# A recommender tower's head on blocks of 128 samples, with the packed interactions as matmul weights

**Profile.** How to read it: one execution, slowest core, us unless ns; L and a number is a source line. 1 busy time by engine, 2 the same in 40 slices (tenths; PEclk the granted TensorE clock), 3 DMA queues, 4 the chain that set the end, 5 groups by cost and what they waited for, 6 DMA issues and landing times.

```text
span 615.7 us, 17512 instructions
## 1 busy us (share of the span) xinstructions
PE 528.4 (86%) x7251; PEld 401.1 (65%) x7251; DVE 370.2 (60%) x583; ACT 286.6 (47%) x632; POOL 404.2 (66%) x420
## 2 busy tenths in 40 slices
PE   1778688696989999699889996999979898997787
PEld 1646454574867777476767784878667686775575
DVE  6627765688486657566656666566756576665020
ACT  1234654564454545454535554355545463553312
POOL 5777777777777777777777777777777777600000
PEclk9999989888899999999979999899989998999989
DMA  7412211521152114411161115211521126101300
GB/s 225 155 27 61 62 29 27 117 67 25 28 119 68 29 28 92 95 28 27 30 155 30 28 29 143 42 26 30 116 69 28 30 41 144 25 3 36 96 0 1
DMA packets 62332, 37.06 MB, mean 60 GB/s; under 512 B 46129, under 2 KB 54193, under 8 KB 62001
## 3 DMA queue, kind: packets, MB, share of 16 engines
q1 hardware_dynamic: 48658, 22.30, 13.6%
q0 software_dynamic: 13312, 13.66, 12.3%
q10 hardware_dynamic: 288, 0.01, 0.0%
HBM read 27.01 MB, written 8.92 MB: 58 GB/s over the span
## 4 chain that ended last, share of the span: by engine, by line
POOL 63%; issue 20%; PE 11%; DVE 3%; ACT 2%; DMA 1%; ACTq 0%
POOL rows L393 63%; PE head_ps L513 4%; PE head_ps L522 2%; PE head_ps L488 2%; PE u_ps L445 1%; PE z_ps L473 1%; PE y_ps L462 1%; DVE items L882 1%; DVE y_sum L875 1%; DVE o_mem L901 1%; ACT y_sq L689 1%; PE head_ps L529 0%; DMA rows<-in_table,idx_all 0%; PE y_ps L459 0%; ACT head_mem L737 0%
## 5 line engine op out<-in xcount | busy, mean ns | idle before, releaser
L393 POOL DMA_INDIRECT rows<-in_table,idx_all x416 | 404.0, 971 | 131.3 <-issue 126.5
L875 DVE TENSOR_REDUCE y_sum<-y_sq 128x32 f32<-128x1024 f32 x64 | 77.6, 1212 | 25.6 <-ACT y_sq L689 24.7
L445 PE MATMUL u_ps<-pat,rows_n 128*64 128x192 f32 (+4 forms) x1024 | 87.7, 318 | 0.0
L413 PEld LDWEIGHTS front_ps<-eye_sb,rows 128*128 128x128 f32 x208 | 23.3, 149 | 93.7 <-DMA rows<-in_table,idx_all 67.4
L445 PEld LDWEIGHTS u_ps<-pat,rows_n 128*64 128x64 f32 x1024 | 74.5, 146 | 12.7 <-issue 11.5
L882 DVE TENSOR_TENSOR items<-y_ps,y_inv 128x1024 f32<-128x1024 f32 x64 | 78.4, 1225 | 2.6
L701 ACT ACTIVATE pair_mem<-z_ps 128x272 f32<-128x272 f32 x64 | 40.8, 637 | 79.3 <-PE z_ps L473 78.9
L413 PE MATMUL front_ps<-eye_sb,rows 128*128 128x128 f32 x208 | 39.6, 307 | 41.4 <-DMA rows<-in_table,idx_all 40.4
L689 ACT ACTIVATE y_sq<-y_ps 128x1024 f32<-128x1024 f32 x64 | 65.4, 1021 | 20.9 <-PE y_ps L462 20.5
L462 PE MATMUL y_ps<-u_sb,ws_g 64*128 64x512 f32 x256 | 68.0, 608 | 0.0
L473 PEld LDWEIGHTS z_ps<-items 128*32 128x32 f32 x4096 | 47.5, 111 | 29.3 <-DVE items L882 18.5
(11 more groups left out here) (121 smaller groups left out, 730.6 us busy)
## 6 DMA issues: line engine op xcount, KB each, us to landing
spill<-pair_mem SPq DMA_DIRECT2D x32, 272.0 KB
rows<-in_table,idx_all POOLq DMA_INDIRECT x416
dense_mem<-in_dense SPq DMA_DIRECT2D x4, 512.0 KB, 4.5
dense_mem<-in_dense SPq DMA_DIRECT2D x8, 256.0 KB, 3.5
packed<-spill SPq DMA_DIRECT2D x32, 60.0 KB
head_mem<-in_wl SPq DMA_DIRECT2D x1, 1280.0 KB
w_sb<-in_w SPq DMA_DIRECT2D x1, 1280.0 KB
packed<-spill SPq DMA_DIRECT2D x8, 108.0 KB
```

Of the source, the lines that this page charges most:

```text
L393: pool.indirect_dma_start(rows[h][:, t, :], None, table, bass.IndirectOffsetOnAxis(ap=idx_all[:, at:at + 1], axis=0)).then_inc(gathered[h] ...
L413: ins = nc.tensor.transpose(front_ps[:, m * P:(m + 1) * P], src, eye_sb[:])
L445: ins = nc.tensor.matmul(u_ps[64 * x:64 * x + 64, par, (lo - b0) * PROJ:(hi - b0) * PROJ], rows_n[:, ch * CHUNK_TILES + t, :], pat[:, t, l ...
L875: V.tensor_reduce(out=y_sum[:], in_=y_sq[:], axis=AX, op=ALU.add).then_inc(y_summed, 1)
```

**Starting point.**

- median of 3 runs: 618.44 us (617.9 to 619.15)
- profiled execution: 617.64 us, its span 615.7 us
- TensorE matmul (PE) busy: 528.4 us, 86% of the span
- TensorE weight load (PEld) busy: 401.1 us, 65%
- VectorE (DVE) busy: 370.2 us, 60%
- ScalarE (ACT) busy: 286.6 us, 47%
- GpSimd (POOL) busy: 404.2 us, 66%
- chain of waits that ended last: GpSimd 63%, issue 20%, PE 11%, DVE 3%, ACT 2%, DMA 1%
- granted TensorE clock, mean: 0.963 of full speed

**Computes.**

```python
x = layer_norm(dense @ Wd.T, gd, bd)                      # (B, 128)
y = layer_norm(einsum('bnd,ed->bne', e, Ws), gs, bs)      # e: (B, 26, 64) rows of 26 tables by ids
y = layer_norm(einsum('bne,pn->bep', y, Wsi), gsi, bsi)   # (B, 128, 32)
T = concatenate([x[:, None, :], swapaxes(y, 1, 2)], 1)    # (B, 33, 128)
Z = einsum('bnd,bmd->bnm', T, T)                          # pairwise products
out = layer_norm(Z[:, tril_i, tril_j] @ Wl.T, gl, bl)     # 528 -> 512
z = out * (arange(512) < 384)
h = relu(concatenate([z, dense], 1) @ W_top1 + b_top1)    # 768 -> 512
h = relu(h @ W_top2 + b_top2)                             # 512 -> 256
return h @ W_top3                                         # 256 -> 1
```

**Patch.** The spill, the packing and the whole head work on blocks of 128 samples (four units) in place of 256. The packed data of a block are now the weights of o's matmuls and Wl streams through in rows of 512, so o has samples on partitions and its 512 outputs along the row, in one PSUM bank. One ScalarE instruction squares o and adds up each row (`accum_out`); the root, the reciprocal and the scaling work with one value per partition. Three transposes then turn the 384 outputs in use back for h1. h1, h2 and the last row run on 128 columns. u_ps has one PSUM bank where it had two, since the head takes three. The packing takes 13 transfers a block where it took 19 a pass, as the short strips are joined four to one (`CORNERS`). The one-time preparation of the weights, not shown, moves from slots 0 to 12 to slots 0 to 8 of the first units.

```diff
 PIECES = []
 for p0, q0, nq, step0, row0 in STRIPS:
     done = 0
+    if step0 == LAST:
+        continue
     for n in CUTS.get(PROJ - p0, (PROJ - p0,)):
         PIECES.append((p0 + done, n, q0, nq, step0, row0 + done))
         done += n
-PACK_DMAS = len(PIECES) + 2
+CORNERS = [(25, 24, 7, 65), (29, 28, 3, 97)]
+PACK_DMAS = len(PIECES) + len(CORNERS) + 2
+HALF = BODY // 2
+BLK_SLOTS = HALF // UNIT
+O_FIRST = 9
 
 
...
         sel_mem = sb("sel_mem", [P, 4, STEPS, PROJ])
         selp_sb, selq_sb, sel_a, sel_b = [sel_mem[:, n] for n in range(4)]
         cs_sb = lines
-        o_mem = sb("o_mem", [P, 2, BODY])
-        o_std, o_inv = o_mem[:, 0], o_mem[:, 1]
-        x_rows = o_mem[:].rearrange("p h n -> p (h n)")
-        head_mem = sb("head_mem", [P, (O_CH + 2 * Z_CH + 4 + H2_CH) * BODY])
-        head_rows = head_mem[:].rearrange("p (c n) -> p c n", n=BODY)
+        x_rows_mem = sb("x_rows_mem", [P, X_CHUNK])
+        x_rows = x_rows_mem[:]
+        o_var = sb("o_var", [P, 1])
+        o_std = sb("o_std", [P, 1])
+        o_inv = sb("o_inv", [P, 1])
+        head_mem = sb("head_mem", [P, STEPS * MAXD])
         at = 0
         head_parts = []
         for n in (O_CH, Z_CH, Z_CH, 4, H2_CH):
-            head_parts.append(head_rows[:, at:at + n, :])
+            head_parts.append(head_mem[:, at * HALF:(at + n) * HALF])
             at += n
-        o_sq, o_sb, z_sb, h1_sb, h2_sb = head_parts
+        o_sq, o_sb = head_parts[0:2]
+        z_sb, h1_sb, h2_sb = [t.rearrange("p (c n) -> p c n", n=HALF) for t in head_parts[2:5]]
 
         wl_sb = head_mem[:, 0:STEPS * MAXD].rearrange("p (s o) -> p s o", s=STEPS)
         gl_sb = sb("gl_sb", [P, Z_CH])
...
 
 
         front_ps = ps("front_ps", [P, 512])
-        u_ps = ps("u_ps", [P, 2, 512])
+        u_ps = ps("u_ps", [P, 512])
         y_ps = ps("y_ps", [P, 2, 512])
         z_ps = ps("z_ps", [P, 512])
-        head_ps = ps("head_ps", [P, 4, BODY])
+        head_ps = ps("head_ps", [P, 3, 512])
+        o_ps = head_ps[:, 2, :]
 
...
 
 
 
-        x_slots = {0: 1, 3: 2, 8: 3}
+        x_slots = {0: 1, 3: 2, 6: 3}
         halves = [slice(0, STEPS // 2), slice(STEPS // 2, STEPS)]
 
         def prepares(i):
             return isinstance(i, int) and i < 2
 
-        def place(c):
-
-            return 2 * (c % 2) + c // 2
+        def h1_place(c):
+
+            return head_ps[:, c % 2, (c // 2) * HALF:(c // 2 + 1) * HALF]
+
+        def h2_place(c):
+
+            return head_ps[:, c % 2, 2 * HALF:3 * HALF]
+
+        yo_place = o_ps[0:1, 3 * HALF:4 * HALF]
+
+        def of_block(t, o):
+
+            return t.rearrange("p (j h n) -> p h j n", j=4, h=2)[:, o % 2]
+
+        def by_group(t):
+
+            return t.rearrange("p (j n) -> p j n", j=4)
 
         def head_slots(i, per_slot, s):
 
-            for back, step in per_slot.get(s, ()):
-                j = i - back
-                if not isinstance(j, int) or 0 <= j < PASSES:
-                    step(j)
-
-        def head_rest(steps):
-
-            for j in (PASSES - 2, PASSES - 1):
-                for i in (PASSES, PASSES + 1):
-                    for s in range(SLOTS):
-                        for per_slot in steps(j % 2):
-                            for back, step in per_slot.get(s, ()):
-                                if i - back == j:
-                                    step(j)
+            for back, step in per_slot.get(s % BLK_SLOTS, ()):
+                o = s // BLK_SLOTS - back
+                if not isinstance(i, int) or 0 <= 2 * i + o < BLOCKS:
+                    step(i, o)
+
+        def head_rest(early, late):
+
+            first = PASSES * SLOTS
+            for group in (range(BLOCKS - 1), range(BLOCKS - 1, BLOCKS)):
+                for t in range(first, first + 3 * BLK_SLOTS):
+                    for per_slot in (early, late):
+                        for back, step in per_slot.get(t % BLK_SLOTS, ()):
+                            k = t // BLK_SLOTS - back
+                            if k in group:
+                                step(k // 2, k % 2)
 
 
...
-            def repack(i, par):
-
-                if at_start(i):
-                    sp.wait_ge(x_pe, X_CHUNKS)
-                sp.wait_ge(pairs_done, 8 * i + 8)
-                load(head_in[par], dense_sb[par], dense[:, :, bass.ds(i * BODY, BODY)])
-                wait(sp, packed_low, 3 * i)
+            def repack(k):
+
+                sp.wait_ge(pairs_done, 4 * k + 4)
+                wait(sp, packed_low, 2 * k)
+                room = spill[k % 2, :, :, 0:HALF]
                 for j in range(4):
-                    sp.dma_start(spill[par, :, :, 64 * j:64 * j + 64].rearrange("q p n -> p q n"),
-                                 pairs[par][32 * j:32 * j + 32]).then_inc(spilled, 16)
-                sp.wait_ge(spilled, 64 * i + 64)
+                    sp.dma_start(room[:, :, UNIT * j:UNIT * j + UNIT].rearrange("q p n -> p q n"),
+                                 pairs[k % 2][32 * j:32 * j + 32]).then_inc(spilled, 16)
+                sp.wait_ge(spilled, 64 * k + 64)
                 for p0, n, q0, nq, step0, row0 in PIECES:
                     sp.dma_start(packed[row0:row0 + n, step0:step0 + nq, :],
-                                 spill[par, 1 + q0:1 + q0 + nq, p0:p0 + n].rearrange("q p n -> p q n")
+                                 room[1 + q0:1 + q0 + nq, p0:p0 + n].rearrange("q p n -> p q n")
                                  ).then_inc(repacked, 16)
+                for p0, q0, n, row0 in CORNERS:
+                    sp.dma_start(packed[row0:row0 + 4 * n, LAST, :],
+                                 room[1 + q0:5 + q0, p0:p0 + n, :]).then_inc(repacked, 16)
                 for row0, q in ((0, 0), (PROJ, ITEMS - 1)):
-                    sp.dma_start(packed[row0:row0 + PROJ, LAST, :], spill[par, q]).then_inc(repacked, 16)
+                    sp.dma_start(packed[row0:row0 + PROJ, LAST, :], room[q]).then_inc(repacked, 16)
+                wait(sp, h1_done, 4 * k - 4)
+                for m in range(D_CH):
+                    load(head_in[k % 2], by_group(dense_sb[k % 2][:, m, :]),
+                         of_block(dense[:, m, k // 2 * BODY:k // 2 * BODY + BODY], k))
 
             sp.wait_ge(zeroed, 8)
-            passes(sp, repack)
-            sp.wait_ge(yo_copied, PASSES)
+            for k in range(BLOCKS):
...
-            def o_mm(i, piece):
+            def o_mm(i, o, piece):
 
                 if piece == 0:
-                    pe.wait_ge(packed_low, 3 * i + 3)
-                    wait(pe, yo_copied, i)
-                todo = [(c, st) for c in range(O_CH) for st in range(STEPS)]
-                size = -(-len(todo) // 5)
-                for c, st in todo[piece * size:(piece + 1) * size]:
-                    if c >= 2 and st == 0:
-                        pe.wait_ge(o_squared, O_CH * i + c - 1)
-                    for m, (w, x) in enumerate(((wl_h, packed_h), (wl_l, packed_h), (wl_h, packed_l))):
-                        ins = nc.tensor.matmul(head_ps[:, place(c), :], w[:, st, c * P:(c + 1) * P], x[:, st, :],
-                                               start=(st == 0 and m == 0), stop=(st == LAST and m == 2))
-                    if st == LAST:
-                        ins.then_inc(o_done, 1)
-
-            def ov_mm(i):
-                pe.wait_ge(o_squared, O_CH * (i + 1))
-                pe.wait_ge(o_added, 2 * (i + 1))
-                for c in (0, O_CH - 1):
-                    ins = nc.tensor.matmul(head_ps[:, place(Z_CH), :], ones_sb[:], o_sq[:, c, :],
-                                           start=(c == 0), stop=(c == O_CH - 1))
-                ins.then_inc(ov_done, 1)
-
-            def h1_mm(i, par, c, parts):
-
-                if c < 2 and parts[0] == 0:
-                    pe.wait_ge(o_stdd, i + 1)
-                    pe.wait_ge(head_in[par], (i - par + 2) * 8)
-                elif parts[0] == 0:
-                    pe.wait_ge(h1_relu, 4 * i + c - 1)
-                else:
-                    pe.wait_ge(zn_done, i + 1)
-                for n in parts:
+                    pe.wait_ge(packed_low, 4 * i + 2 * o + 2)
+                    wait(pe, zn_done, 2 * i + o)
+                    last = isinstance(i, int) and 2 * i + o == BLOCKS - 1
+                    wait(pe, yo_copied, BLOCKS - 1 if last else 2 * i + (o - 1))
+                todo = [(st, w, x) for st in range(STEPS)
+                        for w, x in ((wl_h, packed_h), (wl_l, packed_h), (wl_h, packed_l))]
+                for n in (range(O_FIRST), range(O_FIRST, len(todo)))[piece]:
+                    st, w, x = todo[n]
+                    ins = nc.tensor.matmul(o_ps, x[:, st, :], w[:, st, :], start=(n == 0), stop=(n == len(todo) - 1))
+                if piece == 1:
+                    ins.then_inc(o_done, 1)
+
+            def z_turn(i, o):
+                pe.wait_ge(o_scaled, 2 * i + (o + 1))
+                for m in range(Z_CH):
```

(270 more changed lines are left out.)

34 lines of the change are left out of this document (16 added, 18 removed).

**After the run.** Run time went down by 3.0%.

The changed kernel takes 600.52 us (median of 4 runs, 596.64 to 602.07) against 618.8 us (now 4 runs, 617.9 to 619.95): a ratio of 0.9696, with a 95% interval of 0.9662 to 0.9731, so 3% faster. The profiled execution took 601.88 us with a span of 600.1 us, 15.6 us less than the span before.

What follows compares the result with a forecast made beforehand. GpSimd's gathers were taken to pace the loop, TensorE to have slack, the gain to lie in the tail: 3.4 + 5.5 + 1.5 + 2.2 + 1.4 + 0.5 - 2.5 = 12 us, perhaps 1 more; 606 us, 599 to 614.

Steps and rivals of the forecast that it cites:

- The loop keeps its pace: In the loop, TensorE's added work of some 0.4 us a unit stays under its slack of 0.9, so GpSimd's gathers still set the pace.
- strongest other way: New steps crowd TensorE's in-order stream, a unit takes 0.5 us longer than its gathers: 30 us lost, 636 us; slower 0.09.
- The extra work of h1 and h2: On TensorE, 112 matmuls of 128 columns at 0.14 us replace 56 of 256 at 0.22: about 3 us more a pass.
- From the last pair copy to the split: In the tail, 17.4 us falls to 14 with half the samples and 13 transfers; the previous head takes back 2 to 3.
- The last block's head: In the tail: o gains 5.5 us, the stretch to h1 1.5, h1 2.2, h2 1.4, smaller copies 0.5.
- the 1 us more: Perhaps 1 us more gained where fewer idle stretches keep the clock up.

**Why the prediction was right, and where its terms were off.**

The prediction said that GpSimd's gathers set the pace of the loop, that the change keeps that pace, and that the gain is in the tail behind the last unit: 606 us, in a range of 599 to 614, for 12 us gained. Measured were 600.52 us and 18.3 us gained. Direction and place were right. Several terms were off, and some of the misses cancelled. Between the two profiled executions the span fell by 15.6 us, 3.6 more than the forecast: 2.4 of these come from the stretch up to the last split and 1.3 from before the last pair copy.

- **The main cause.** Behind the last pair copy, what is left is the rest of the previous head and then one whole head, and both now work on 128 samples in place of 256. That tail shrank from 49.85 to 35.58 us, 14.3 of the 15.6 us by which the two profiled spans differ: 3.3 us up to the last split and 11.0 us behind it. With the packing started every eight units again, and so every head step one block later, two blocks were left behind the copy, 33.6 us passed from it to the last split instead of 14.15, and the kernel took 620.14 us, against 600.26 for the changed one and 617.91 for the one before on the same chip.
- **The loop keeps its pace: right, but only with the new form of o.** The last gather began at 534.43 us, 534.80 before. The prediction's strongest other way, a TensorE too full to follow the gathers, did not happen; it is real, though. With blocks of 128 and o in its old form (60 matmuls of 128 columns, 6.6 us a block, instead of 15 of 512, 3.5 us) TensorE was busy 69.88 of 70 us. The last gather began at 534.46 us even so, but the last pair copy ended 11.2 us later, and the kernel took 624.96 us. Block size alone is thus no gain; it needs a form of o whose work on TensorE does not grow with it. The new form on passes of 256 was not run.
- **The extra work of h1 and h2: over-priced.** The prediction took 0.14 us for a matmul of 128 columns, from six that took 0.83 us, and came to 3 us more in each pass of 256 samples. Those 0.83 us run from the first start to the last end, and one such matmul alone is recorded with 0.29 us (289 ns, the mean of its line on the page of the kernel before), most of it while its neighbours run too. In the changed kernel 16 matmuls of h2 start at 546.81 us and the next operation at 548.70: 0.118 us each. 112 of these against 56 of 0.22 us make about 0.9 us more. TensorE's busy time in 320 us of the loop rose by 5.4 us and its waiting for rows fell by 5.2, 0.13 us a unit where 0.4 was forecast.
- **From the last pair copy to the split: a step that failed.** The prediction took the 17.4 us before for the time of the transfers, put 14 us for those of half the samples, and let the previous block's head, some 18 us, take back 2 to 3 us. But in the kernel before the split already came directly behind the previous pass's head (result copied at 582.40 us, one more copy at 582.79, split at 583.30), so those 17.4 us were that head's. In the changed kernel the previous block's head ended 14.0 us behind the copy (result copied at 578.50 us) and the split followed at 578.67: 14.15 us in all, 3.3 us less than before, not 0.9. With the packing started every eight units, where the split did wait for a transfer, packed data were there 12.2 us after the copy. So transfers and head overlap almost fully, the longer one counts once, and what became shorter is the head; that 14 us was also the estimate for the transfers is luck. That the packing goes out in 13 transfers and not 19 adds nothing: with 19 the stretch was 14.16 us and the time 599.67 us.
- **The last block's head: right as a sum, not in its parts.** o fell by 4.2 us where 5.5 was forecast: its first 3.5 us ran at 1.2 GHz after TensorE had been idle (granted clock 0.52), so 15 matmuls took 5.33 us instead of 3.5. The 9.5 us from which the forecast started held such a stretch too (4.4 us at 0.50), and a forecast of about 4 us leaves no room for one. h1 fell by 1.5 instead of 2.2: it too begins at half the clock (0.50), and its eight matmul instructions on the dense data, done during the norm before, now lie inside the stretch. The norm (2.1 against 1.5), h2 (1.9 against 1.4), and the splits and the end (1.3 against 0.5) gave more. Together 11.0 us against 11.1; that these misses cancel is luck.
- **The clock: no sign of the 1 us more** that the prediction held possible from a clock kept up by fewer idle stretches. The mean granted clock was 0.949 in the profile of the changed kernel and 0.963 in the one before; over all runs it lay between 0.949 and 0.968 with the change and between 0.941 and 0.964 without.
- **Not foreseen:** 1.3 us by which the last pair copy ends sooner; why stays open. And the medians differ by 18.3 us, the profiled executions by 15.8 (617.64 and 601.88): single runs of the changed kernel lie between 596.6 and 602.1 us, and the profiled one is among the longest.

**What to carry to other kernels.**

When a source that the change leaves alone paces the loop, what counts is how much work is left behind its last item: make the last portion small, and check that every step also stays cheap at the smaller size. o's matmuls, each with its own weights, cost almost as much on 128 columns (0.110 us) as on 256 (0.117 us), so it paid to make that operand the weights that leaves the long row to stream (15 matmuls of 0.235 us for 60 of 0.110). Before a stretch is put down to transfers, look at what its last instruction waited for, or came directly behind. Price an operation by the distance between starts in a long run of it, not by the length of a short group.

**What the runs showed of the hardware.**

o's matmuls each load 128 columns of weights. At the full clock (granted 1.00) they started 0.110 us apart with 128 columns of data (36 in 3.97 us, in the run with the old form of o on blocks of 128) and 0.117 us apart with 256 (in the kernel before, 22 steps from 548.50 to 551.09 us), so that half the columns saved next to nothing; with 512 columns they started 0.235 us apart in the changed kernel. At half the clock (0.50) the distance was 0.213 us both with 128 columns (from 596.97 to 604.01 us of that run) and with 256 (from 585.99 to 590.26 us of the kernel before). It is not so for the fp32 matmuls of h1 and h2: 0.118 us with 128 columns and 0.22 with 256.

The Trainium skill, "TensorE: Matmul & The Clock Gate", section "LDWEIGHTS (loading the stationary operand)", gives a weight load of P columns P / 1.2 ns, that is 107 ns for 128. If loads follow each other without a gap, that is an estimate of the least distance, and the 0.110 and 0.117 us at the full clock lie just above it; the 0.213 us at half the clock is twice as long, so there that figure is not what sets the distance. No run here changed the load alone, so this reading is not proved.

The square sum that ScalarE accumulates along the row costs a second short instruction of 0.19 us beside the 0.60 us of the square. It replaces two additions and two matmuls, and the root and the reciprocal now work on one column where they had 256.
